# Encoder and edge counting of a graph network: two stages made into one of 25 steps

## The diff under test

`stage_encode` and `stage_count` become `stage_encode_count`. A first block loads weights and edges, makes the tables of the counting, and multiplies the encoder's second weight by `wg` once: `w21 = W2ᵀ·wg` (1024 x 264) and `b21` for the bias. `w2` shares its memory with the edges, so it is loaded when the edges have been used. A second block has 25 steps; in each, an engine's list of work holds one block of the encoder and eight counting groups, in an order written out by hand. The encoder's block has one product with `w21` (8 chunks of 264 columns) where it had those with `w2` and `wg`, and the copies between them are gone; the bias is added by VectorE when it takes the result. One-hots have four buffers instead of two, and are made three groups ahead. The writes of zeros to `ffn_in` and `xs_d` start with the second block. `cnt` stays allocated longer. `project_attention_vectors` is moved, not changed. Shown is the core of the diff; `turn_x`, `first`, `turn_z` and `normalise` do what the encoder did before.

```diff
+NL = 4
...
+def stage_encode_count(nc, C, A):
...
+            w2 = sb("w2", [P, KC, F]); pr = w2[0:CP, :, :].bitcast(I32).rearrange("p i (e t) -> p i e t", t=2); hi = sb("hi", [CP, 2, EG], I32)
...
+                    sp.dma_start(w2[0:CP, :, :].bitcast(I32),
+                                 C.edges[0:CG * EG, :].rearrange("(i p e) t -> p i (e t)", i=2, e=EG)).then_inc(s_pr, 16)
+                    sp.dma_start(wg[:, :, 0:D], A["W1T"].rearrange("(c p) f -> p c f", p=P)).then_inc(s_w, 16)
...
+                    sp.wait_ge(s_turn, 2)
+                    sp.dma_start(b1, A["le_b1"].rearrange("(a f) -> a f", a=1)).then_inc(s_w, 16)
+                    sp.dma_start(w2[:, :, :], A["le_W2"].rearrange("(c p) f -> p c f", p=P)).then_inc(s_w, 16)
...
+                    nc.vector.tensor_copy(keyT[:, :, :], p_k[:, :, 0:ET * CP]).then_inc(s_tab, 1)
+                    ln_stats(nc, v, None, C.X, mv, st, rstd, s_st, s_var, s_std, 1e-5)
+                    v.wait_ge(s_turn, 2)
+                    nc.vector.tensor_copy(lowT[:, :, :], p_k[:, :, 0:ET * CP]).then_inc(s_tab, 1)
+
+                    v.wait_ge(s_w, 16 * NW)
...
+                    nc.vector.memset(C.cnt[:, :, :].rearrange("p b d -> p (b d)").bitcast(I32)[:, words // 2:words], 0).then_inc(s_zero2, 1)
+                    v.wait_ge(s_wa, 1)
+                    nc.vector.tensor_copy(wg[:, :, D:D + 2 * H], p_f[:, 0:KC * 2 * H].rearrange("p (c h) -> p c h", c=KC)).then_inc(s_wac, 1)
...
+                    for c in range(0, FC + 1, 2):
+                        v.wait_ge(s_p, c + 1)
+                        o = w21[:, c, :] if c < FC else b21[:, :]
+                        nc.vector.tensor_copy(o, p_z[:, 0, 0:D + 2 * H]).then_inc(s_pc, 1)
...
+                    for c in range(FC + 1):
+                        if c >= 2:
+                            pe.wait_ge(s_pc if c % 2 == 0 else s_pca, c // 2)
+                        for kc in range(KC):
+                            lhs = w2[:, kc, c * P:c * P + P] if c < FC else b2r[:, kc, :]
+                            t = nc.tensor.matmul(p_z[:, c % 2, 0:D + 2 * H], lhs, wg[:, kc, :], start=(kc == 0), stop=(kc == KC - 1))
+                        t.then_inc(s_p, 1)
...
+        L = [sb(f"L{k}", [P, ET, P], BF16) for k in range(NL)]; away = [sb(f"away{k}", [P, ET, P], BF16) for k in range(2)]
+        R = [sb(f"R{k}", [P, ET, CK], BF16) for k in range(NL)]
...
+        per = -(-CG // NB)
...
                 def one_hots(g):
-                    k = g % 2
                     i, p = divmod(g, CP)
-                    if g >= 2:
-                        v.wait_ge(s_cnt, g - 1)
+                    if g >= NL:
+                        v.wait_ge(s_cnt, g - NL + 1)
                     for j in range(ET):
-                        nc.vector.tensor_scalar(R[k][:, j, :], ramp16[:, :], keyT[:, i, j * CP + p:j * CP + p + 1], None, ALU.is_equal).then_inc(s_oh, 1)
+                        nc.vector.tensor_scalar(R[g % NL][:, j, :], ramp16[:, :], keyT[:, i, j * CP + p:j * CP + p + 1], None, ALU.is_equal).then_inc(s_oh, 1)
 
                 def add(g):
...
-                v.wait_ge(s_zero, 2)
-                one_hots(0)
-                for g in range(CG):
-                    if g + 1 < CG:
-                        one_hots(g + 1)
-                    add(g)
...
+                def moments(b):
+                    for c in range(2):
+                        v.wait_ge(s_u, b * 2 + c + 1)
+                        nc.vector.bn_stats(st2[:, c, :], p_u[:, c, :]).then_inc(s_bn, 1)
+                    v.wait_ge(s_bn, b * 3 + 2)
+                    if b >= 1:
+                        v.wait_ge(s_z, b * 2)
+                    nc.vector.bn_aggr(mv2[:, :], st2[:, :, :].rearrange("p a s -> p (a s)")).then_inc(s_bn, 1)
+                    v.wait_ge(s_bn, b * 3 + 3)
+                    nc.vector.tensor_scalar(sd2[:, :], mv2[:, 1:2], 1e-5, None, ALU.add).then_inc(s_var2, 1)
+
+                def scaled(b, c):
+                    if c == 0:
+                        v.wait_ge(s_sd, b + 1)
+                        nc.vector.reciprocal(rs2[:, :], sd2[:, :]).then_inc(s_rs, 1)
+                        v.wait_ge(s_rs, b + 1)
+                        if b >= 1:
+                            v.wait_ge(s_zT, b * 2)
+                    nc.vector.tensor_scalar(z[:, c * 512:c * 512 + 512], p_u[:, c, :], mv2[:, 0:1], rs2[:, 0:1], ALU.subtract, ALU.mult).then_inc(s_z, 1)
+
+                def features(b):
+                    v.wait_ge(s_f, b + 1)
+                    nc.vector.tensor_tensor(feat[:, b, :, 0:HD], p_f[:, 0:D].rearrange("p (h d) -> p h d", h=H), b21[:, 0:D].rearrange("p (h d) -> p h d", h=H), ALU.add).then_inc(s_row, 1)
+                    nc.vector.tensor_tensor(C.ler[:, b * 2 * H:(b + 1) * 2 * H], p_f[:, D:D + 2 * H], b21[:, D:D + 2 * H], ALU.add).then_inc(s_row, 1)
+
+                nc.vector.memset(one[:, :], 1.0).then_inc(s_one, 1)
+                for b in range(3):
+                    normalise(b)
+                for g in range(NL - 1):
+                    one_hots(g)
+                moments(0)
+                scaled(0, 0)
+                scaled(0, 1)
+                for b in range(NB):
+                    for j in range(per):
+                        g = b * per + j
+                        if g + NL - 1 < CG:
+                            one_hots(g + NL - 1)
+                        if g < CG:
+                            add(g)
+                        if b + 1 < NB:
+                            if j == 4:
+                                moments(b + 1)
+                            if j == 5:
+                                scaled(b + 1, 0)
+                            if j == 6:
+                                scaled(b + 1, 1)
+                        if j == 6:
+                            features(b)
+                        if j == 7 and b + 3 < NB:
+                            normalise(b + 3)
 
             @block.scalar
             def _(act):
-                act.wait_ge(s_one, 1)
-                act.wait_ge(s_tab, 2)
-                for g in range(CG):
+                def near(g):
+                    i, p = divmod(g, CP)
                     k = g % 2
-                    i, p = divmod(g, CP)
                     if g >= 2:
                         act.wait_ge(s_L, g - 1)
                     for j in range(ET):
                         nc.scalar.activation(away[k][:, j, :], C.iota[:, :], ACT.Abs, bias=lowT[:, i, j * CP + p:j * CP + p + 1]).then_inc(s_away, 1)
                     act.wait_ge(s_away, (g + 1) * ET)
-                    if g >= 2:
-                        act.wait_ge(s_cnt, g - 1)
-                    nc.scalar.activation(L[k][:, :, :], away[k][:, :, :], ACT.Relu, bias=one[:, 0:1], scale=-1.0).then_inc(s_L, 1)
+                    if g >= NL:
+                        act.wait_ge(s_cnt, g - NL + 1)
+                    nc.scalar.activation(L[g % NL][:, :, :], away[k][:, :, :], ACT.Relu, bias=one[:, 0:1], scale=-1.0).then_inc(s_L, 1)
+
+                def copy_x(b):
+                    act.wait_ge(s_xT, b + 1)
+                    if b >= 2:
+                        act.wait_ge(s_u, b * 2 - 2)
+                    nc.scalar.copy(xT[b % 2][:, :], p_x[:, 0:KC * P]).then_inc(s_xTc, 1)
+                    nc.scalar.copy(ohT[b % 2][:, :], p_x[0:ST, KC * P:KC * P + P]).then_inc(s_xTc, 1)
+
+                def root(b):
+                    act.wait_ge(s_var2, b + 1)
+                    nc.scalar.activation(sd2[:, :], sd2[:, :], ACT.Sqrt).then_inc(s_sd, 1)
+
+                def affine(b, a):
+                    if a == 0 and b >= 1:
+                        act.wait_ge(s_f, b)
+                    act.wait_ge(s_zT, b * 2 + a + 1)
+                    for c in range(4 * a, 4 * a + 4):
+                        nc.scalar.activation(zT[:, c, :], p_z[:, a, (c % 4) * P:(c % 4) * P + P], ACT.Relu, bias=bcol[:, c:c + 1], scale=gcol[:, c:c + 1]).then_inc(s_zTc, 1)
+
+                copy_x(0)
+                act.wait_ge(s_one, 1)
+                for g in range(NL - 1):
+                    near(g)
+                root(0)
+                for b in range(NB):
+                    for j in range(per):
+                        g = b * per + j
+                        if j == 0 and b + 1 < NB:
+                            copy_x(b + 1)
+                        if j < 2:
+                            affine(b, j)
+                        if g + NL - 1 < CG:
+                            near(g + NL - 1)
+                        if j == 4 and b + 1 < NB:
+                            root(b + 1)
 
             @block.tensor
...
+                def count(g):
+                    if g >= CG:
+                        return
                     pe.wait_ge(s_oh, (g + 1) * ET)
                     pe.wait_ge(s_L, g + 1)
                     if g >= 2:
                         pe.wait_ge(s_add, g - 1)
                     for j in range(ET):
```

(199 more changed lines are left out.)

284 lines of the change are left out of this document (126 added, 158 removed).

## The program it belongs to

```python
lab = emb[input_labels]                         # 24 labels, 256 features
x = jnp.concatenate([features, lab], axis=-1)   # features: layer norm of the input
x = x @ le_W1.T + le_b1                         # 512 -> 1024
x = (x - mu) * jax.lax.rsqrt(var + 1e-05) * ln_g + ln_b
x = jax.nn.relu(x)
h = x @ le_W2.T + le_b2                         # 1024 -> 256
feat = (h @ W1.T).reshape(-1, H, HID)           # 256 -> 256, first attention layer
el = jnp.einsum('nhd,hd->nh', feat, attn_l)
er = jnp.einsum('nhd,hd->nh', feat, attn_r)
e = jax.nn.leaky_relu(el[src] + er[dst], NEG_SLOPE)
...                                             # softmax over the edges of each dst
out = jax.ops.segment_sum(a[:, :, None] * feat[src], dst, num_segments=N)
```

## Where the time went without the edit

| | |
|---|---|
| median of 3 runs | 4055.49 us (4052.21 to 4060.49) |
| profiled execution, own time | 4055.5 us |
| its span in the profile | 4053.7 us |
| mean granted clock of TensorE | 0.804 |
| TensorE matmul busy | 2924.3 us (72%) |
| VectorE busy | 2586.2 us (64%) |
| ScalarE busy | 1311.6 us (32%) |
| GpSimd busy | 1089.9 us (27%) |

### Profiler output for the unedited kernel

The page is one execution under the profiler, slowest core; times in us unless marked ns, Lnnn a source line. Parts: engine busy times, 40 slices in busy tenths (PEclk is TensorE's granted clock), DMA queues, the critical chain, the costliest instruction groups (busy, mean ns, idle before and its releaser), DMA issues. The chain is left out here.

```text
span 4053.7 us, 53087 instructions
## 1 busy us (share of the span) xinstructions
PE 2924.3 (72%) x18081; PEld 1497.0 (37%) x18082; DVE 2586.2 (64%) x5415; ACT 1311.6 (32%) x2684; POOL 1089.9 (27%) x1226
## 2 busy tenths in 40 slices
PE   0699566689998699992379765566667766672995
PEld 0476111133434444341246432123223322332884
DVE  3443888889997599997144197666776667671001
ACT  0243799900000000000112101455555555451331
POOL 0000000000000000000200455777777777752002
PEclk9999788889998599996589886566666666665997
DMA  1400000000000100000133234888778787854002
GB/s 52 127 13 13 10 1 1 1 33 12 11 14 15 48 12 22 11 4 3 28 124 99 69 101 156 235 237 239 238 240 240 236 238 239 240 167 170 30 34 76
DMA packets 246650, 388.86 MB, mean 96 GB/s; under 512 B 85046, under 2 KB 173476, under 8 KB 244732
## 3 DMA queue, kind: packets, MB, share of 16 engines
q0 software_dynamic: 81728, 261.09, 21.4%
q1 hardware_dynamic: 150178, 112.99, 9.2%
q10 hardware_dynamic: 14492, 11.60, 0.9%
HBM read 333.75 MB, written 52.35 MB: 95 GB/s over the span
## 5 line engine op out<-in xcount | busy, mean ns | idle before, releaser
L1981 POOL DMA_INDIRECT strips_G<-tab_d,ixq x882 | 843.4, 956 | 273.3 <-issue 272.6
L1001 PE MATMUL dense_p_o<-dense_W,feat 128*32 128x512 f32 (+1 forms) x8400 | 881.2, 543 | 27.6 <-DVE dense_W L943 27.4
L943 DVE SCALAR_TENSOR_TENSOR dense_W<-dense_B,steep,cnt 128x512 f32<-128x512 f32 (+1 forms) x1400 | 848.7, 678 | 61.7 <-PE dense_p_o L1001 49.7
L1001 PEld LDWEIGHTS dense_p_o<-dense_W,feat 128*32 128x32 f32 x8400 | 362.3, 109 | 517.3 <-DVE dense_W L943 231.2
L2149 PE MATMUL strips_p_sg<-strips_sv,strips_oh 128*32 128x512 f32 x1800 | 378.4, 928 | 91.0 <-DVE strips_sv L2021 90.2
L2011 DVE TENSOR_TENSOR strips_tv<-strips_G,strips_p_b 128x1024 f32<-128x1024 f32 x225 | 274.4, 1220 | 230.0 <-DMA strips_G<-tab_d,ixq 193.9
L2138 PE MATMUL strips_p_b<-strips_wrs,strips_ohT 96*128 96x256 bf16 x900 | 205.7, 375 | 289.2 <-DVE strips_ohT L1992 266.5
L1373 POOL MEMSET route_up<- 128x128 f32 x1 | 0.2, 205 | 1435.7 <-POOLq L139 1435.7
L2021 DVE TENSOR_TENSOR strips_sv<-strips_G,strips_p_s 128x1024 f32<-128x1024 f32 x225 | 272.2, 1210 | 104.8 <-ACT strips_p_s L2095 104.8
L808 PE MATMUL count_p_c<-count_R,count_L 128*128 128x500 bf16 x784 | 238.7, 435 | 137.7 <-issue 65.4
L2095 ACT ACTIVATE strips_p_s<-strips_tv 128x1024 f32<-128x1024 f32 x225 | 231.4, 1028 | 316.7 <-DVE strips_sv L2021 301.2
(11 more groups left out here) (411 smaller groups left out, 3825.5 us busy)
## 6 DMA issues: line engine op xcount, KB each, us to landing
strips_row<-dlr_d SPq DMA_DIRECT2D x225, 96.0 KB
experts_ew<-in_ew SPq DMA_DIRECT2D x16, 1024.0 KB
strips_G<-tab_d,ixq POOLq DMA_INDIRECT x882
dense_B<-rise_d SPq DMA_DIRECT2D x12, 1024.0 KB
dense_Wd<-in_fWd ACTq DMA_DIRECT2D x1, 8192.0 KB
tab_d<-feat SPq DMA_DIRECT2D x50, 128.0 KB
tab_d<-gated_in_rowg SPq DMA_DIRECT2D x25, 256.0 KB, 2.0
wr_d<-gated_in_wp SPq DMA_DIRECT2D x25, 192.0 KB
```

The costliest lines, as they stand in the source:

```text
L943: o = nc.vector.scalar_tensor_tensor(out=out, in0=rise, scalar=C.steep[:, q * H + h:q * H + h + 1], in1=count, op0=ALU.max, op1=ALU.mult)
L1001: m = nc.tensor.matmul(p_o[c % 2][h * MT:(h + 1) * MT, a, 0:n], feat[:, q, h, lo:lo + MT], W[t % 2][:, h, 0:n], start=(q == 0), stop=(q == ...
L1981: gp.indirect_dma_start(out=G[g % RING][:, j, :], out_offset=None, in_=C.tab3[:, :], in_offset=bass.IndirectOffsetOnAxis(ap=C.ixq[:, b * H ...
```

## Expected

Encoder bound by TensorE, counting by ScalarE; merged, three engines near 460 to 480 us. Start 165 + filling 8 + loop 510 = 683 against 811, saving 128: 3928 us, range 3895 to 3985.

## Measured

| | before | after |
|---|---|---|
| median | 4058.86 us (4052.21 to 4061.55, 8 runs) | 3883.35 us (3880.19 to 3888.81, 8 runs) |
| span of the profiled execution | 4053.7 us | 3877.2 us |
| mean granted clock | 0.804 | 0.813 |

What follows compares the result with a forecast made beforehand.

Steps and rivals of the forecast that it cites:

- The main cause: Encoder and counting: the first bound by TensorE, the second by ScalarE, 673 us together from 138; merged, busy times add per engine.
- The start of the loop: Preparation ahead of the mixed loop: tables, memset, w2's later load and small products put its start at 165 us instead of 138.
- 8.26 us of memset: Counting's memset, within the 27 us between encoder and counting; it was to stand ahead of the loop instead.
- the 18 small products: Preparation of the merged weights, ahead of the mixed loop: about 10 us.
- the term for the loop: Mixed loop of encoder and counting: three engines near 460 to 480 us, at 93% about 510 us.
- an assumed 93%: Mixed loop: three engines near 460 to 480 us won't overlap perfectly; at 93% the loop takes about 510 us.
- 8 us of filling: Mixed loop: the pipeline fills for 8 us more, after the start at 165 us.
- TensorE's 480 us: TensorE's busy time in the mixed loop: 489 us summed, about 480 with the product of weights replacing two products.
- less if the clock stays near 1.00: TensorE in the mixed loop: its busy time of about 480 us would be lower at that clock; no size given.
- the bound of 116: Encoder's product of weights on TensorE: 400 rows of 264 columns, at most 0.289 us each, 116 for 95.1 + 28.9.
- The prediction's own sum for it: ScalarE's busy time in the mixed loop: counting plus encoder minus 15.6 us of hT copies is 461 us.
- The way to slower: Mixed stage with TensorE at 1.2 GHz, 0.5: encoder 484, counting 412, 896 us; kernel about 4320 us; chance of slower 0.05.

## Review

### Why the prediction was too small: the loop was priced at 518 us and took 468

The prediction was 3928 us, 3895 to 3985, a saving of 128 us; measured were 3883.35 and 173.

**The main cause was foreseen.** The prediction said that the encoder, bound by TensorE, and the counting, bound by ScalarE, would run under each other. With the same code but the 25 encoder blocks ahead of the 196 counting groups, the kernel took 4011.49 us. So interleaving made 127 of the 173 us. That is the main cause of the measured outcome.

**The start of the loop came out as said.** It was put at 165 us, 27 later than before, and is at 165.75 in the trace. Of its parts the 8.26 us of memset is in the trace as it was priced, and the 18 small products, put at about 10 us, are worth 8.6 us: by that much earlier the loop begins with the two products put back.

**The step that failed is the term for the loop.** It took the sums of busy time, 461 us for ScalarE to 480 for TensorE, and at an assumed 93% put the loop at about 510 us (480 us at 93% are 516; 510 belongs to 474), with 8 us of filling 518 together. Loop and filling took 468 us, 165.75 to 634.13. That is the whole miss: of the profiled executions the changed one is 176.5 us shorter, 48 more than was predicted. Both factors were off:

- TensorE's 480 us became 398. The prediction had "less if the clock stays near 1.00" and did not price it. The counting products ran at a granted clock of 0.97 to 1.00 where they had had 0.86, and took 195.6 us instead of 238.7; the product with the merged weights took 93.1 us instead of the bound of 116. The other 16 us are not parted by the groups of the trace. Busy time taken at a clock of 0.86 and a product priced at its upper bound made TensorE the largest, and it isn't.
- The largest is ScalarE. The prediction's own sum for it was 461 us, and the trace has 453. It is busy 98.6% of the steady stretch, not 93%.

**What lets ScalarE run without a stop is the depth of the buffers, which the prediction didn't mention.** With two buffers instead of four, one-hots one group ahead instead of three, the kernel took 3948.26 us, 67 us more, and the loop's stretch is 539 us instead of 473, with ScalarE's 455 us of work in it. That is 85%, so 93% would even have been too good there. With TensorE's granted clock at 1.00 in both, a step took 21.00 us with two buffers and 18.67 with four, so most of the 67 us does not come from the clock. With four, the predicted 461 us of ScalarE at 98.6% would have given 468 in place of 510, and a time near 3886.

**The rest of the saving, 46 us, is not overlap.** It stays when the parts run one after the other: the encoder alone falls from 269.9 to 228 us, the 26.7 us between the stages go, counting gains 5, and the longer preparation takes 28 back. How much of the encoder's 42 us is the product of weights was not measured in that order. Inside the interleaved loop the product of weights is worth 36 us. It takes 31 us from TensorE and 15.6 us from ScalarE, and adds 8.6 us ahead of the loop. With the two products put back, TensorE waited 2.4 us in each step for ScalarE's copy between them. That is for one placing of that copy.

**The way to slower did not come about.** It had TensorE at its lower level (1.2 GHz, 0.5) through the whole stage. The granted clock of the loop is 0.99. In the kernel before, in counting alone, TensorE is busy 64 of 100 us, waits in most groups, and has 0.86; in the mixed loop it is busy 85 to 87 of 100, and its waits are 1.3 us at most. Two of the loop's 23 full steps still have 0.91, and they are no longer than the others.

**What the slack of the other engines is worth.** VectorE is busy 92% and TensorE 86% of the steady stretch. It was expected that work added there would hardly show. Yet 28 us of useless work on VectorE cost 39 us, 25 us on TensorE cost 27, and 31 us on ScalarE cost 25, each to about 8 us. In the traces of the first two nearly the whole loss is ScalarE waiting for one instruction, the variance from VectorE: 43.0 and 36.7 us where it had been 1.6. For TensorE the trace also shows what the loss hangs on. In three steps of the loop its clock stayed at 1.00, and there a step with the added products took 18.91 us against 18.67. In the others the clock was 0.92, and a step took about 20.5. The changed kernel has steps at 0.91 that take 18.67. So TensorE did have the room that its idle time promised. The added work used it up, and the next disturbance, the lower clock, showed in full. With more on VectorE every full step was at 0.92, so VectorE's own room is not known; which came first there, the later work or the lower clock, is open.

### What to carry to other kernels

Two stages that are bound by different engines are worth interleaving by hand; price the loop by the sum of each engine's busy time, with TensorE's at the clock that it will have when it is kept at work, and take the largest. Whether the loop reaches that sum hangs on how many items each engine may be ahead: here going from one group ahead in two buffers to three in four took ScalarE from 85% to 96% of the whole stretch, worth 67 us. The idle time of the other engines in such a loop is also what absorbs a disturbance: here the changed kernel took a fall of the clock for nothing, and with a group's products added to TensorE each fall cost 1.6 us. Test by adding work, look at what the fullest engine waits for, and read the clock step by step before calling such idle time room or no room.

### What the runs showed of the hardware that was not expected

In the preparation VectorE's instructions end only when a memset of GpSimd does. From the timeline of the kernel after:

```profile
108.62 8.29 POOL L503 MEMSET cnt<- 128x9837 int32 x1
108.72 8.24 DVE L512 COPY encode_iotaS<-iota 128x72 f32<-128x72 f32 x1
113.43 3.53 DVE L516 CAST prep_d<-prep_w 98x2 f32<-98x2 int32 x1
113.51 3.98 DVE L517 TENSOR_SCALAR prep_hi<-prep_w 98x1024 int32<-98x1024 int32 x1
```

The same copy without a memset beside it, in the kernel before:

```profile
107.56 0.21 DVE L506 COPY encode_iotaS<-iota 128x72 f32<-128x72 f32 x1
```

A copy of 72 elements on each of 128 partitions took 8.24 us, ending at 116.96 when the memset ended at 116.91, against 0.21 us. The next two VectorE instructions, from 113.43 and 113.51 on, also ended only after it (3.53 and 3.98 us, where the kernel before has 0.16 and 0.69). The Trainium skill, "SBUF — State Buffer", section "Who interferes with whom", says that a VectorE copy in a mode that uses both ports and a GpSimd instruction share a pair of ports, which the one that starts first holds for its whole length, while the other blocks. The trace fits that: the memset starts 0.10 us before the copy. That the copy ran in such a mode no run here shows. The table's other half is zeroed by VectorE (8.26 us) on the chain to the loop. Moving either was not tried, so what of the preparation's 58 us this costs is open.

The granted clock of TensorE falls after some of its waits and not after others, and a fall makes a small delay larger. With the added products on TensorE, two steps (208.66 to 227.57 us and 246.48 to 267.04 us) have the same waits before their counting products, and only in the second does the clock fall:

```profile
213.30 1.01 PE L794 MATMUL mix_p_c<-mix_R,mix_L 128*128 128x500 bf16 x4 [1.03 <-DVE cnt L672]
...
216.05 1.01 PE L794 MATMUL mix_p_c<-mix_R,mix_L 128*128 128x500 bf16 x4 [1.30 <-DVE cnt L672]
...
251.13 1.01 PE L794 MATMUL mix_p_c<-mix_R,mix_L 128*128 128x500 bf16 x4 [1.03 <-DVE cnt L672]
...
253.88 1.83 PE L794 MATMUL mix_p_c<-mix_R,mix_L 128*128 128x500 bf16 x4 [1.30 <-DVE cnt L672]
```

Four products take 1.83 us instead of 1.01, and the four encoder products behind them 2.74 instead of 1.88. With more work on VectorE there is a wait of 2.33 us in each step and a clock of 0.92; with the encoder's two products put back there is one of 2.39 us in each step, TensorE is busy only 82 of 100 us, and the clock is 1.00 throughout. What decides between the two is not shown by these runs.
